# Attention steps: other orders of tiles and two interleaved VectorE chains

## The diff under test

VectorE: `begin` is cut into four pieces that the last `update` of the group before takes in between its levels; `update_early(g + 1, 0)` is written out between the operations of the window search of group g, with a counting semaphore `level` in place of some drains; the row maximum of tile (g + 2, 0) moves behind the window search, those of group 1 move one place forward; the two operations on the U products of the first step move from the start into the first group's last round; the verdict takes two steps fewer. TensorE: `logits(1, 0)` and the U products move behind the first group's logits, `logits(g + 2, 0)` before the last turn, and in the last group turns run one tile ahead of mixes, in alternating halves of PSUM. ScalarE follows these orders. The two buffers of the last weight tiles are swapped, so that only one store has to end before the first step. In the diff the hunks stand in the order ScalarE (first group, second and third group, last group), TensorE, VectorE; the further levels of the chain stand between `match_replace` and `max` in the way shown for the first ones.

```diff
-                 "raw5": (range(11, NB), (flat(zb), tail), rawT)}
+                 "raw5": (range(11, NB), (tail, flat(zb)), rawT)}
...
-            return 0 if st == 0 and g == NG - 1 and u % 2 else N
+            return 0 if u % 2 and (g == NG - 2 or st == 0 and g == NG - 1) else N
...
-                        for u in range(HEAD, GRP):
-                            evaluate_early(0, 0, u)
+                        evaluate_early(0, 0, 2)
                         exps(1, 0)
+                        evaluate_early(0, 0, 3)
+                        exps(1, 1)
                         evaluate(0, 1)
-                        exps(1, 1)
+                        exps(1, 2)
                         evaluate(0, 2)
-                        exps(1, 2)
                         exps(1, 3)
...
+                    exps(g + 1, 3)
                     turned(g - 1, 1)
-                    if follows:
-                        exps(g + 1, 3)
-                        evaluate_early(g + 1, 0, 0)
+                    evaluate_early(g + 1, 0, 0)
...
+                        for u in range(GRP):
+                            if u + 1 < GRP:
+                                turned(g - 1, u + 1)
+                            mixed(g - 1, u)
+                        continue
...
-                    for b in range(NB):
-                        ...
-                    mm.then_inc(sg("zxf2"), 1)
-                    pe.wait_ge(sg("z_xf2"), 1)
                 for u in range(1, GRP):
                     logits(0, u)
+                logits(1, 0)
+                pe.wait_ge(sg("e_ready"), NB * st + GRP)
+                for b in range(NB):
+                    ...
+                mm.then_inc(sg("zxa1" if st else "zxf2"), 1)
...
                     for u in range(1, GRP):
+                        if u == GRP - 1 and g + 2 < NG:
+                            logits(g + 2, 0)
                         turn_a(g - 1, u)
                         mix_a(g - 1, u)
                     if g + 2 < NG:
-                        logits(g + 2, 0)
                         logits(g + 2, 1)
...
             dve.wait_ge(sg("zxf1"), 1)
-            dve.wait_ge(*stored(NB - 1))
             dve.wait_ge(*stored(NB - 2))
...
                 v.tensor_tensor(move[p], num, slope[p], ALU.mult)
+                if opens is not None:
+                    open_sums(st, opens)
                 dve.drain()
                 v.tensor_scalar(move[p], move[p], STEP_MAX, -STEP_MAX, ALU.min, ALU.max)
+                if opens is not None:
+                    open_log(st, opens)
                 dve.drain()
...
+                if opens is not None:
+                    open_candidate(st, opens)
                 dve.drain()
                 v.reciprocal(inv_b, den)
+                if opens is not None:
+                    aim(st, opens % 2, 0)
...
+                    aim(st, g % 2, 0)
+                    row_max(st, 1, 0)
                     evaluate_first(st)
                 for i in range(rounds(g)):
+                    if g == 0 and st == 0 and i == rounds(g) - 1:
+                        dve.wait_ge(sg("zxf2"), 1)
+                        step(v.tensor_tensor(pb[:, :, :], high4, over(wsum[:, :], D), ALU.mult))
+                        tell(v.tensor_tensor(zb[:, :, :], zb[:, :, :], pb[:, :, :], ALU.add), "z_xf2")
...
-                    evaluate(st, g, i, ((g + 1, 3) if g else (1, i + 1)) if g + 1 < NG else None)
+                    evaluate(st, g, i, (g + 1, 3 if g else i + 2) if g + 1 < NG else None)
...
-                if 0 < g < NG - 1:
-                    begin(st, g + 1)
...
-                    if u == 0 and g == 0:
-                        row_max(st, 1, 3)
-                    if u == 1 and g == 0:
-                        begin(st, 1)
...
-                if g + 1 < NG:
-                    update_early(st, g + 1, 0)
-                if g + 2 < NG:
-                    row_max(st, g + 2, 0)
+                if ahead_too:
+                    dve.wait_ge(sg("act_sums"), sums_before(st, g + 1) - 2 * GRP * (EARLY - 1))
+                    v.scalar_tensor_tensor(out=both_q, in0=act_sign, scalar=N + 1e-3, in1=t, op0=ALU.add, op1=ALU.mult)
                 dve.drain()
                 v.tensor_reduce(out_vals[:, :, WIN:WIN + 1], seg_top[:, :, :, 7], AX_X, ALU.max)
                 v.tensor_tensor(t1, zs, mass[p], ALU.subtract)
+                if ahead_too:
+                    level[0] += 2
+                    v.reciprocal(inv_a, both_q)
+                    v.scalar_tensor_tensor(out=lo, in0=both_q, scalar=0.5, in1=act_relu, op0=ALU.mult,
+                                           op1=ALU.subtract).then_inc(sg("level"), 2)
                 for u in range(GRP):
                     v.max(window[:, u, 1:9], seg_top[:, u, :, :].rearrange("p s c -> p (s c)"))
+                    if ahead_too and u == 1:
+                        dve.wait_ge(sg("level"), level[0])
+                        v.tensor_tensor(num, to, lo, ALU.subtract)
+                        v.tensor_tensor(den, to, lo, ALU.add)
                 dve.drain()
...
+                if ahead_too:
+                    aim(st, pn, 1)
+                if g + 2 < NG:
+                    row_max(st, g + 2, 0)
...
-                step(v.tensor_tensor(verdict[:, 0, :], t3, cut, ALU.is_ge))
-                step(v.tensor_reduce(flags[:, 0:1], verdict.rearrange("p a b -> p (a b)"), AX_X, ALU.max))
+                step(v.scalar_tensor_tensor(out=verdict, in0=t3, scalar=1.0, in1=cut, op0=ALU.mult, op1=ALU.is_ge,
+                                            accum_out=flags[:, 0:1]))
                 step(v.transpose(flagT, flags))
-                step(v.tensor_reduce(t3[:, 0:1], flagT, AX_X, ALU.max))
```

More of the change, by code:

```diff
@@ L46 @@
 TINY = 1e-30
+ABOVE_ALL = 1e9
 HEAD = 2
@@ L181, in gnn_kernel @@
         both_q, num, den, inv_a, inv_b, part, t1, t3 = (small(GRP) for _ in range(8))
-        verdict = small(2, GRP)
+        verdict = small(GRP)
         seg_top = small(GRP, SEG, 8)
@@ L186, in gnn_kernel @@
         csum, dropped, kept_vals = (small(GRP, WIN) for _ in range(3))
-        out_vals = small(GRP, WIN + 2)
+        out_vals = small(GRP, WIN + 3)
         cut = small(GRP)
@@ L207, in gnn_kernel @@
         flags, flagT = small(32), small(32)
-        quad = small(4)
+        quad = small(4 * 32)
         flag_i = small(8, dt=I32)
@@ L599, in _ @@
                         continue
+                    if not follows:
+                        turned(g - 1, 0)
+                        evaluate(g, EVALS - 1)
+                        for u in range(GRP):
[3 more added lines that the diff above has]
+                        continue
                     turned(g - 1, 0)
-                    if follows:
-                        exps(g + 1, 2)
+                    exps(g + 1, 2)
                     evaluate(g, EVALS - 1)
                     mixed(g - 1, 0)
+                    exps(g + 1, 3)
                     turned(g - 1, 1)
-                    if follows:
-                        exps(g + 1, 3)
-                        evaluate_early(g + 1, 0, 0)
+                    evaluate_early(g + 1, 0, 0)
                     mixed(g - 1, 1)
-                    if follows:
-                        evaluate_early(g + 1, 0, 1)
+                    evaluate_early(g + 1, 0, 1)
                     turned(g - 1, 2)
-                    if follows:
-                        evaluate_early(g + 1, 0, 2)
-                        evaluate_early(g + 1, 0, 3)
+                    evaluate_early(g + 1, 0, 2)
+                    evaluate_early(g + 1, 0, 3)
                     mixed(g - 1, 2)
                     turned(g - 1, 3)
-                    if follows:
-                        evaluate_early(g + 1, 1, 0)
+                    evaluate_early(g + 1, 1, 0)
                     if next_too:
                         exps(g + 2, 0)
-                    if follows:
-                        evaluate_early(g + 1, 1, 1)
+                    evaluate_early(g + 1, 1, 1)
                     mixed(g - 1, 3)
-                    if follows:
-                        evaluate_early(g + 1, 1, 2)
+                    evaluate_early(g + 1, 1, 2)
                     if next_too:
                         exps(g + 2, 1)
-                    if follows:
-                        evaluate_early(g + 1, 1, 3)
+                    evaluate_early(g + 1, 1, 3)
                 if st == 0:
+                    act.wait_ge(*stored(NB - 1))
                     copy(tail[:, 0:DONE], ps[:, 0:DONE], "x_first")
@@ L926, in turn_a @@
                             pe.wait_ge(sg("at_out"), n)
-                    elif g == NG - 1 and u >= 2:
+                    elif g >= NG - 2 and u >= 2:
                         pe.wait_ge(sg("xa_out"), n - 1)
+                    elif g == NG - 2 and u == 1:
+                        pe.wait_ge(sg("e_ready"), NB * (st + 1))
                     elif n and turned_half(st, g, u):
@@ L951, in _ @@
                     pe.wait_ge(sg("z_xf1"), 1)
```

(112 more changed lines are left out.)

6 lines of the change are left out of this document (3 added, 3 removed).

## The computation

```python
def _top_p_attention(X, W1, W2, W3):
    q = X @ W1.T @ W2.T
    k = X @ W3.T
    probs = jax.nn.softmax(q @ k.T / TAU, axis=-1)
    idx = jnp.argsort(-probs, axis=-1)
    sp = jnp.take_along_axis(probs, idx, axis=-1)
    cs = jnp.cumsum(sp, axis=-1)
    keep_sorted = cs - sp < TOP_P                 # TOP_P = 0.9
    mask = jnp.zeros(probs.shape, dtype=bool).at[rows, idx].set(keep_sorted)
    A = probs * mask
    return A / jnp.maximum(A.sum(-1, keepdims=True), 1e-12)

for n in range(STEPS):                            # STEPS = 2
    A = _top_p_attention(Xa, W1, W2, W3)
    Xf = R @ Xf                                   # R: S + I, rows normalised
    Xa = A @ Xa
    Z = Z + Xf @ U1[n].T + Xa @ U2[n].T
```

## Baseline

| | before |
|---|---|
| median of 3 runs | 1318.34 us (1317.98 to 1323.46) |
| profiled execution: own time | 1323.58 us |
| profiled execution: span | 1321.3 us |
| VectorE (DVE) busy | 963.2 us, 73% |
| TensorE (PE) busy | 874.5 us, 66% |
| ScalarE (ACT) busy | 638.8 us, 48% |
| chain that ended last | DVE 45%, PE 26%, ACT 16%, issue 5%, DVEq 4% |

### Profiler output for the unedited kernel

The page is one execution under the profiler, slowest core; times in us unless marked ns, Lnnn a source line. Parts: engine busy times, 40 slices in busy tenths (PEclk is TensorE's granted clock), DMA queues, the critical chain, the costliest instruction groups (busy, mean ns, idle before and its releaser), DMA issues.

```text
span 1321.3 us, 11934 instructions
## 1 busy us (share of the span) xinstructions
PE 874.5 (66%) x3816; PEld 540.1 (41%) x3816; DVE 963.2 (73%) x2089; ACT 638.8 (48%) x728; POOL 39.9 (3%) x57
## 2 busy tenths in 40 slices
PE   3689767929995899953316556578331665655898
PEld 1233455415442344440105536566210543655853
DVE  7899986085677666658979699891897969988420
ACT  5500111035855665616386668633639676852610
POOL 0000000004700000000000000000000000000000
PEclk9999988968997899976557767799755777778899
DMA  8765000083013110310000000000000000121601
GB/s 320 316 229 207 27 0 33 0 358 151 1 64 127 63 80 32 127 63 0 0 0 1 1 1 1 1 1 5 0 0 1 0 1 1 64 70 59 253 34 32
DMA packets 18831, 90.08 MB, mean 68 GB/s; under 512 B 2544, under 2 KB 7888, under 8 KB 8400
## 3 DMA queue, kind: packets, MB, share of 16 engines
q1 hardware_dynamic: 18768, 89.34, 17.6%
HBM read 71.51 MB, written 17.83 MB: 68 GB/s over the span
## 4 chain that ended last, share of the span: by engine, by line
DVE 45%; PE 26%; ACT 16%; issue 5%; DVEq 4%; DMA 3%; SPq 0%; ACTq 0%
DVE matrix_parts L1461 5%; ACT matrix_parts L563 4%; ACT matrix_parts L565 4%; PE ps L879 4%; PE ps L1060 4%; DVE matrix_parts L1367 4%; PE ps L688 3%; DVE matrix_parts L1629 3%; DVE s L1216 3%; PE ps L943 3%; PE ps L933 2%; DVE matrix_parts L1556 2%; DVE matrix_parts L1573 2%; DVE matrix_parts L1220 2%; DVE arena L1167 2%
## 5 line engine op out<-in xcount | busy, mean ns | idle before, releaser
L914 PE MATMUL ps<-s 64*128 64x512 f32 x256 | 98.2, 910 | 170.2 <-ACT matrix_parts L536 134.7
L914 PEld LDWEIGHTS ps<-s 64*128 64x128 f32 x256 | 33.2, 277 | 221.4 <-ACT matrix_parts L536 152.5
L422 ACT ACTIVATE arena<-ps 128x512 f32<-128x512 f32 (+3 forms) x24 | 22.6, 952 | 191.2 <-PE ps L729 91.4
L563 ACT ACTIVATE matrix_parts<-matrix_parts 128x2048 f16<-128x2048 f32 x50 | 99.8, 1997 | 28.1 <-DVE matrix_parts L1420 17.8
L1367 DVE TENSOR_REDUCE matrix_parts<-ps 128x1 f32<-128x2048 f32 x32 | 73.0, 2288 | 50.1 <-PE ps L914 49.7
L536 ACT ACTIVATE matrix_parts<-ps,matrix_parts 128x2048 f32<-128x2048 f32 x26 | 51.1, 1964 | 118.5 <-DVE matrix_parts L1367 118.2
L933 PE MATMUL ps<-ident,matrix_parts 128*128 128x128 f32 x416 | 67.3, 330 | 58.6 <-DVE matrix_parts L1629 24.6
L688 PE MATMUL ps<-matrix_parts,s 128*128 (+1 forms) x372 | 86.8, 391 | 19.2 <-DVE matrix_parts L1220 14.3
L565 ACT ACTIVATE matrix_parts<-matrix_parts 128x2048 f16<-128x2048 f32 x50 | 99.4, 1988 | 0.0
L943 PE MATMUL ps<-pb,matrix_parts 128*128 128x128 f32 x512 | 76.3, 320 | 25.4 <-ACT matrix_parts L545 25.4
L943 PE MATMUL ps<-pa,matrix_parts 128*128 128x128 f32 x512 | 75.7, 319 | 25.2 <-ACT matrix_parts L545 25.2
(11 more groups left out here) (318 smaller groups left out, 1702.0 us busy)
## 6 DMA issues: line engine op xcount, KB each, us to landing
arena<-in_adj SPq DMA_DIRECT2D x26, 1024.0 KB, 4.8
matrix_parts<-in_adjT SPq DMA_DIRECT2D x16, 1024.0 KB, 7.2
matrix_parts<-layer_weights SPq DMA_DIRECT2D x16, 1024.0 KB, 4.8
layer_weights<-arena SPq DMA_DIRECT2D x11, 1024.0 KB, 3.9
layer_weights<-zb SPq DMA_DIRECT2D x5, 1024.0 KB, 3.9
zb<-in_adj SPq DMA_DIRECT2D x3, 1024.0 KB, 7.8
s<-in_adj SPq DMA_DIRECT2D x3, 1024.0 KB, 9.1
arena<-in_W SPq DMA_DIRECT2D x1, 1024.0 KB, 4.8
```

The source lines that it names most:

```text
L563: nc.scalar.activation(unread_relu, e, ACT.Relu, scale=-1.0, bias=t, accum_out=act_relu[:, u:u + 1]).then_inc(sg("act_sums"), 1)
L914: mm = nc.tensor.matmul(ps[:, o:o + CH], qT[rows, (g * GRP + u) * P:(g * GRP + u + 1) * P], kT[rows, c * CH:(c + 1) * CH], start=True, sto ...
```

## Expected

VectorE was taken to set the pace in the two attention steps, through idle time and chains of tiny operations. Its terms summed to 46 us, less 8 us taken back: 38 us, so 1280 us, range 1267 to 1298.

## Measured

Faster: a run takes 2.7% less time than it did.

The changed kernel takes 1285.98 us (median of 4 runs, 1280.46 to 1286.91) beside 1319.57 us of the kernel before (1317.98 to 1323.46): ratio 0.9732, 95% interval 0.9697 to 0.9768. That is 33.6 us less by the medians and 35 us by the ratio. A second comparison of the same two kernels, later, gave 1285.41 beside 1322.33 us, ratio 0.9720 (0.9694 to 0.9745): 36.9 us less by the medians, 37.0 us by the ratio.

What follows compares the result with a forecast made beforehand.

Steps and rivals of the forecast that it cites:

- six terms: Savings forecast in the two attention steps: 10, 6, 11, 11, 5 and about 3 us, 46 us in all.
- lump: 8 us taken back from the 46 us, because with one engine faster the next stands in order behind ScalarE.
- Start: First step's start: VectorE's idle 3.96 us (store) and 6.21 us (U products) both go, 10 us; two operations only move later.
- First group: VectorE's 6.1 us idle for ScalarE's early sums goes in each step, 12 us, less about 3 us a step: net 6.
- Second group: Logits issued one tile earlier end VectorE's waits (8.60 us and alike), 17 us; ScalarE takes back some 3 a step: net 11.
- Weaving the update chain into the window search: The 3.26 us chain on VectorE costs perhaps 1.4 us of issue when woven: 1.8 us in six groups, 11 us.
- The small terms: VectorE's shorter opening, 5 us in six groups, and shorter verdict, about 3 us in eight.
- the opening: Start of a group on VectorE: four levels of 0.25 us, saving 5 us in six groups.
- the verdict: VectorE's verdict: two fewer levels save about 3 us in eight groups.
- The strongest way to slower: Waits only move, row maxima behind openings wait about 4 us each, semaphores eat the weaving's gain: 1326 us; slower 0.03.

## Review

### Why the prediction was right, and where its terms were off

The main cause of the faster time is that VectorE no longer stands idle at three places: at the start of the first step (3.96 us for a store and 6.21 us for the U products), before the first group's window search (6.09 us in each step), and at a row maximum of the second group (8.60 and 8.88 us). With these three orders put back one at a time the kernel was 8.3, 7.3 and 11.0 us slower; with only the update chain unwoven it was 8.1 us slower. So some 27 of 37 us come from the orders and 8 from the woven chain, each of the four figures with 4 to 6 us of uncertainty. The forecast, six terms of 46 us less a lump of 8 us, was 38 us less or 1280 us. The first comparison gave 1285.98 us, 33.6 us less, and the second 1285.41 us, 36.9 us less. The lump had no working behind it, and that it brought the sum so near is luck. Its reason, that work then stands in order behind ScalarE, is what the new waits show.

Start, forecast 10 us: both waits, 3.96 us for the store and 6.21 us for the products, are gone in the trace, and the two moved operations did come back later, as said. The later waits for logits at that place shrank too, from 5.76 us to 3.07 us, which the forecast had left out. With the start put back, the trace has 17.5 us more there and 5.6 us less in the first group, 12 us net. The timed 8.3 us cannot tell 10 from 12.

First group, forecast 6 us net in two steps: the wait of 6.09 us went and one of 2.82 us came, as said (about 3 us). Put back alone, the order cost 7.3 us; some of that belongs to a wait of 2.19 us that only this mixture of old and new order has.

Second group, forecast 11 us net: the waits of 8.60 and 8.88 us went, and 1.85 us came in their place in each step (3.35 us in one step of a second trace), where 3 us had been expected. With only the logits put back, the kernel was 11.0 us slower. The row maximum at this place also moved behind the window search, and no run puts that back by itself.

Weaving the update chain into the window search, forecast 11 us, from 1.8 us in six groups: the 1.4 us that the forecast charged for issue came from no row. Chain and search are in fact 1.8 to 2.3 us shorter, 12.6 us in all, so that the chain of 3.26 us costs about 1.1 us when woven in; but only about 8 us reach the end. The candidate that ScalarE waits for now comes later, since its chain runs at the pace of the search: with the weaving alone on the kernel before, ScalarE waited 5.44 us for it instead of 3.30 us. VectorE then waits for what ScalarE does with it, and for these waits the forecast had no term but the lump. In the changed kernel the row maximum ahead of the first group's masks, which had not waited before, waits 3.65 and 4.00 us in the two steps for logits that stand behind ScalarE's sums; at the end of the third group VectorE waits 1.98 and 1.74 us for the sums. The wait in the first group comes with the weaving and the row maximum that moved with it: it was 3.48 us with these two alone on the kernel before, 3.65 us with the first group's old order put back, and 2.38 us with the chain unwoven but the row maximum left behind the search. On the kernel before, the weaving alone even made the first group 1.2 to 1.5 us longer.

The small terms were too large. By its own 0.25 us a level the forecast would have had 6 us for the opening (four levels, six groups) and 4 us for the verdict (two levels, eight groups); it took 5 and 3 us without saying why. The opening saves 0.55 us a group: from the last update's start to the next pass it was 4.02 us plus 0.98 us of opening, and is 4.45 us, so 3 us in six groups. The verdict, the test whether a row needs the general search, saves less than 0.2 us a group: from its first wide reduction to its end it went from 2.18 to 2.01 us, since the four copies are now 32 wide and the last reduction 128 wide; that is 1.4 us in eight groups. The row maximum ahead of the masks hides even that in half of the groups. No run isolates either term.

The last groups and the turn between the steps, which the forecast left at zero, gave nothing: 111.0 and 110.2 us in two traces of the changed kernel instead of 109.9, and 48.7 and 49.4 us instead of 47.2. Running the turns one tile ahead of the mixes there lets TensorE finish earlier, while VectorE's search still sets when the next mask comes. No run isolates that part, so what it costs is open. Between the steps the six traces with the new turns have 47.6 to 49.4 us and the two with the old ones 47.2 and 47.4 us, so it may be between 0.2 and 2.2 us.

The strongest way to slower, that the waits would only move, came true in part: 2.8, 3.7 and 1.9 us a step did move. It fell short because the new waits are much shorter than those they replaced.

### What to carry to other kernels

Where engines pass work to and fro in program order, read what each wait would become, not only that it goes: here 6.1 us became 2.8 us, 8.6 us became 1.9 us, and a shortened chain woven into another was worth about 8 of its 12 to 13 us. Put each part back by itself in the finished kernel: the costs of the four parts, 7.3 to 11.0 us, each lay beyond their uncertainty of 4 to 6 us, which says that none was dead weight. A part that finishes an engine's work earlier without anyone waiting for it, as the turns in the last group, showed no gain here.

### What the runs showed of the hardware

Independent small operations on VectorE overlap. The timeline of the changed kernel, one level of the update chain and the first operation of the next:

```profile
634.18 0.17 DVE L1384 TENSOR_TENSOR matrix_parts<-matrix_parts 128x4 f32<-128x4 f32 x1
634.26 0.15 DVE L1385 TENSOR_TENSOR matrix_parts<-matrix_parts 128x4 f32<-128x4 f32 x1
634.33 0.16 DVE L1387 TENSOR_TENSOR matrix_parts<-matrix_parts 128x4 f32<-128x4 f32 x1
634.40 0.16 DVE L1388 TENSOR_TENSOR matrix_parts<-matrix_parts 128x4 f32<-128x4 f32 x1
634.63 0.18 DVE L1390 RECIPROCAL matrix_parts<-matrix_parts 128x4 f32<-128x4 f32 x1
```

Each lasts 0.15 to 0.18 us, but within a level they start 0.07 to 0.08 us apart; the next level, which needs their results and stands behind a `drain()` in the program, starts 0.23 us after the last one. This is what the weaving uses: by these rows an operation put into another chain's level costs 0.07 to 0.08 us, half its length, while a level of its own costs 0.23 us or more. The Trainium skill (VectorE: DVE Perf Modes, "The DRAIN you can't avoid") says that the next operation does not start before the pipe has emptied, and adds that one which is not held starts earlier; these rows agree with the addition.

TensorE's granted clock at the last masks of the first step. First the kernel before, timeline of TensorE:

```profile
886.32 4.04 PE L933 MATMUL ps<-ident,matrix_parts 128*128 128x128 f32 x32 [1.62 <-ACT s L422]
```

The same place by stretches of 10 us: busy time of TensorE, its weight loads, VectorE, ScalarE and GpSimd, then PEclk (1.00) and DMA:

```profile
884.00:894.00 10.00, 8.24 (x66) 7.11 (x64) 9.23 (x10) 5.22 (x3) 0.00 (x0) 1.00 0.00 1
```

The changed kernel, timeline of TensorE:

```profile
858.02 5.34 PE L937 MATMUL ps<-ident,matrix_parts 128*128 128x128 f32 x32 [12.04 <-DVE matrix_parts L1691]
```

and its stretch, with PEclk 0.73:

```profile
856.00:866.00 10.00, 7.75 (x53) 7.54 (x54) 8.93 (x10) 3.65 (x2) 0.00 (x0) 0.73 0.00 0
```

Having stood idle for 12.04 us instead of 1.62 us, TensorE had a granted clock of 0.73 on the mean of that stretch, between its two levels of 1.2 and 2.4 GHz, instead of 1.00, the upper one; the 32 transposes took 5.34 us instead of 4.04 us. All six traces with the new order of turns show it: TensorE stands idle 10.4 to 12.7 us there, and these transposes take 5.00 to 6.35 us, while in the two traces with the old order it is 1.6 and 1.9 us idle and 4.04 us. They stand on the way to the next step, where VectorE waits for the logits: the new order of the turns paid for its early end with a slower restart. The Trainium skill (TensorE: Matmul & The Clock Gate, Part 1) says that the array's clock is gated between 1.2 and 2.4 GHz by how busy it has been of late; the rows agree.
